# A vision tower on one core: the Mamba scan with its drive formed on TensorE, the expert loop in lots of four groups of 128, three shared slices and the gate weights ahead of the loop

## The edit

The scan: B is no longer broadcast by DMA. dtx and the rows of B are transposed once on TensorE; ScalarE scales the identity by a column of B (`b_diag`), and TensorE's product of dtxT and `b_diag` is the drive, in one of four PSUM banks, from which VectorE scans. VectorE also multiplies by C, which GpSimd did. The loop over states is unrolled.

The experts: an expert's two groups are 128 and 64 slots, all computed as 128. A turn takes four groups, with four buffers of weights, rows and results; the number of groups is rounded up to four. The product up of one group is followed by the product down of the group before it. The load of the down weights is cut in two, at partition 112. GpSimd scatters each group's result to a table ordered by token and choice, which six plain DMAs read back behind the loop. That table has 3200 rows, where the table of slots had 24,672, and is cleared by one DMA instead of twelve. The last three shared slices and the gate weights are computed ahead of the loop.

```diff
+SLOTS = 128
+HALVES = (SLOTS, CAP - SLOTS)
+GROUPS = NE * len(HALVES)
+LOT = 4
...
 # scan, SyncE
-                        sp.dma_start(b_all[:, k, :], bc_dram[...].broadcast_to((P, NT))).then_inc(bc_in[k], 16)
-                        sp.dma_start(c_all[:, k, :], bc_dram[...].broadcast_to((P, NT))).then_inc(bc_in[k], 16)
+                    sp.dma_start(c_all[:, n % C_SLOTS, :], c_dram[n:n + 1, :].broadcast_to((P, NT))).then_inc(c_in[n % C_SLOTS], 16)
 # scan, GpSimd
-                            pool.tensor_tensor(out_n[:, k % 2, c, :], state[:, k % 2, c, :], c_all[:, k, :], ALU.mult).then_inc(out_ready, 1)
 # scan, TensorE
+                def make_drive(j):
+                    n, c = divmod(j, MC)
+                    if c == 0:
+                        pe.wait_ge(diag_ready, n + 1)
+                    if j >= DRIVE_BANKS:
+                        pe.wait_ge(state_ready, j - DRIVE_BANKS + 1)
+                    for t in range(T):
+                        last = pe.matmul(ps[:, j % DRIVE_BANKS, t * P:(t + 1) * P], lhsT=dtxT[:, t, c, :], rhs=b_diag[:, n % 2, t, :],
+                                         start=True, stop=True)
+                    last.then_inc(drive_ready, 1)
+                for j in range(NS * MC):
+                    pe.wait_ge(out_ready, j + 1)
+                    pe.matmul(ps[:, 5 + j % MC, :], lhsT=s.ident[:, :], rhs=out_n[:, j // MC % 2, j % MC, :], start=False, stop=False,
+                              skip_group_check=True).then_inc(out_summed, 1)
+                    if j + DRIVE_BANKS < NS * MC:
+                        make_drive(j + DRIVE_BANKS)
 # scan, VectorE
-                            last = dve.tensor_tensor(drive[:, c, :], dtx[:, c, :], b_all[:, k, :], ALU.mult)
+                            last = dve.tensor_tensor_scan(state[:, n % 2, c, seq], decay[:, n % 2, c, seq],
+                                                          ps[:, (n * MC + c) % DRIVE_BANKS, seq], 0.0, ALU.mult, ALU.add)
...
+                        dve.tensor_tensor(out_n[:, n % 2, c, :], state[:, n % 2, c, :], c_all[:, n % C_SLOTS, :], ALU.mult).then_inc(out_ready, 1)
 # scan, ScalarE
+                        last = act.activation(b_diag[:, n % 2, t, :], s.ident[:, :], ACT.Identity, scale=dbcT[:, t, R + n:R + n + 1])
 # experts, SyncE
+                    for k in range(LOT):
+                        load_up(k, no[k])
+                        if k > 0:
+                            load_down(k - 1, no[k - 1])
+                    load_down(LOT - 1, no[LOT - 1])
...
+                for k in range(TOP):
+                    sp.dma_start(back[:, k, :, :], y_dram[k * NT:(k + 1) * NT, :].rearrange("(t p) d -> p t d", p=P)).then_inc(back_in[k], 16)
 # experts, GpSimd
-                for k in range(TOP):
-                    for t in range(T):
-                        pool.indirect_dma_start(out=back[:, k, t, :], ..., in_=y_dram, in_offset=...read_at[:, k, t:t + 1]...)
+                    for k in range(LOT):
+                        fetch(k, i + 1, group(i + 1, k))
+                    for k in range(LOT):
+                        if k > 0:
+                            settle(k - 1, i)
+                        put(k, i, group(i, k))
+                    settle(LOT - 1, i)
 # experts, TensorE: ahead of the loop, and its turn
+                for j in range(S_POOL, SI):
+                    shared_up(j)
+                pe.wait_ge(s_silu, SI)
...
+                    for k in range(LOT):
+                        transpose_rows(k)
+                    for k in range(LOT):
+                        up(k)
+                        if k > 0:
+                            down(k - 1)
+                    down(LOT - 1)
-                for j in range(S_POOL, SI):
-                    shared_up(j)
 # experts, VectorE, ahead of the loop
+                pick(sig_k, sig, range(1))
+                shared_hidden(S_POOL)
+                pick(sig_k, sig, range(1, 2))
+                shared_hidden(S_POOL + 1)
```

More of the change, by code:

```diff
@@ L83, in clear_table @@
 def clear_table(sp, s, zeros, cleared):
[L85 to L88, removed]
+    sp.dma_start(s.y_of_pair.rearrange("r d -> (r d)").rearrange("(p n) -> p n", p=P), zeros[:, :]).then_inc(cleared, 16)
 def ln_vector(dve, s, y, x, n, var_ready, rstd_ready):
@@ L449 @@
 PAD = KW - 1
-BC_SLOTS = 4
+C_SLOTS = 4
+DRIVE_BANKS = 4
 def mamba_stage(nc, s, a):
@@ L528, in _ @@
                 sp.wait_ge(dbc_ready, 1)
[L529 to L537, removed]
+                sp.dma_start(c_dram, dbc[R + NS:R + 2 * NS, :]).then_inc(c_stored, 16)
+                sp.wait_ge(c_stored, 16)
+                for n in range(NS):
+                    if n >= C_SLOTS:
+                        sp.wait_ge(out_ready, (n - C_SLOTS + 1) * MC)
+                    sp.dma_start(c_all[:, n % C_SLOTS, :], c_dram[n:n + 1, :].broadcast_to((P, NT))).then_inc(c_in[n % C_SLOTS], 16)
             @block.gpsimd
@@ L623, in _ @@
                     dve.drain()
-                    dve.tensor_tensor(dtx[:, c, :], dt[:, c, :], xc[:, c, :], ALU.mult)
+                    dve.tensor_tensor(dtx[:, c, :], dt[:, c, :], xc[:, c, :], ALU.mult).then_inc(dtx_ready, 1)
                     dve.tensor_scalar(soft[:, c, :], xc[:, c, :], cols[:, c, KW + 2:KW + 3], None, ALU.mult).then_inc(skip_ready, 1)
[L626 to L633, removed]
-                            last = dve.tensor_tensor(drive[:, c, :], dtx[:, c, :], b_all[:, k, :], ALU.mult)
[L635 to L646, removed]
@@ L648, in _ @@
+                dve.wait_ge(out_summed, NS * MC)
                 for c in range(MC):
@@ L688, in _ @@
                 act.wait_ge(dt_ready, MC)
[L689 to L695, removed]
+                act.wait_ge(dbcT_ready, 1)
+                for n in range(NS):
+                    if n >= 2:
+                        act.wait_ge(drive_ready, (n - 1) * MC)
+                    for t in range(T):
+                        last = act.activation(b_diag[:, n % 2, t, :], s.ident[:, :], ACT.Identity, scale=dbcT[:, t, R + n:R + n + 1])
+                    last.then_inc(diag_ready, 1)
+                    for c in range(MC):
+                        if n >= 2:
+                            act.wait_ge(state_ready, (n - 2) * MC + c + 1)
+                        act.activation(decay[:, n % 2, c, :], dt[:, c, :], ACT.Exp, scale=a_log[:, c, n:n + 1]).then_inc(decay_ready, 1)
 NI = 464
@@ L797, in moe_stage @@
[L797 to L806, removed]
@@ new lines, in moe_stage @@
+        w_d.append(w_room[0:IK, (LOT - 1) * up_size:(LOT - 1) * up_size + IN_ * D].rearrange("p (m d) -> p m d", m=IN_))
+        act_g = [sb(f"moe_act_g{k}", [IK, IN_, SLOTS]) for k in range(2)]
+        row_at = [sb(f"moe_row_at{k}", [SLOTS, 1], u32) for k in range(LOT)]
+        put_at = [sb(f"moe_put_at{k}", [SLOTS, 1], u32) for k in range(LOT)]
+        reuse = tok_here[:, :, :, :].rearrange("p k t n -> p (k t n)")
+        sizes = (IN_ * SLOTS, DC * SLOTS, D, D)
+        starts = [LOT * sum(sizes[:i]) for i in range(len(sizes))]
@@ new lines, in reused @@
+        def reused(i, k):
+            return reuse[:, starts[i] + k * sizes[i]:starts[i] + (k + 1) * sizes[i]]
+        hidT = [reused(0, k)[0:IK, :].rearrange("p (m n) -> p m n", m=IN_) for k in range(LOT)]
+        rowsT = [reused(1, k)[0:DK, :].rearrange("p (c n) -> p c n", c=DC) for k in range(LOT)]
+        rows = [reused(2, k) for k in range(LOT)]
+        y = [reused(3, k) for k in range(LOT)]
+        gu_in = [sem(f"moe_gu_in{k}") for k in range(LOT)]
+        d_in = [sem(f"moe_d_in{k}") for k in range(LOT)]
@@ new lines, in moe_stage @@
+        row_at_set = [sem(f"moe_row_at_set{k}") for k in range(LOT)]
+        rows_in = [sem(f"moe_rows_in{k}") for k in range(LOT)]
+        rows_transposed = [sem(f"moe_rows_transposed{k}") for k in range(LOT)]
+        rowsT_ready = [sem(f"moe_rowsT_ready{k}") for k in range(LOT)]
+        gu_product = [sem(f"moe_gu_product{k}") for k in range(LOT)]
+        silu_ready = [sem(f"moe_silu_ready{k}") for k in range(LOT)]
+        hid_ready = [sem(f"moe_hid_ready{k}") for k in range(LOT)]
+        y_product = [sem(f"moe_y_product{k}") for k in range(LOT)]
@@ L818, in moe_stage @@
+        y_ready = [sem(f"moe_y_ready{k}") for k in range(LOT)]
+        put_at_set = sem("moe_put_at_set")
+        row_at_seen, y_seen = sem("moe_row_at_seen"), sem("moe_y_seen")
+        y_free = sem("moe_y_free")
+        y_stored = sem("moe_y_stored")
         back = tok_here
@@ new lines, in settle, with group @@
+                def settle(k, lot):
+                    pool.wait_ge(y_stored, (lot * LOT + k + 1) * 16)
+                    pool.sem_inc(y_free, 1)
+                def group(lot, k):
+                    return pool.value_load(list_g[0:1, bass.ds(LOT * lot + k, 1)], min_val=0, max_val=GROUPS)
+                for k in range(LOT):
+                    fetch(k, 0, pool.value_load(list_g[0:1, k:k + 1], min_val=0, max_val=GROUPS))
```

(28 more changed lines are left out.)

285 lines of the change are left out of this document (151 added, 134 removed).

## The program it belongs to

```python
# Mamba: 384 channels, 16 states
dA  = exp(dt[..., None] * A)
dBu = dt[..., None] * Bm[:, :, None, :] * xc[..., None]
def step(h, inputs):                       # scan over the sequence
    a_t, b_t, c_t = inputs
    h = a_t * h + b_t
    return h, einsum('bdn,bn->bd', h, c_t)
...
# experts: E = 128, K = 6 of them per token, CAP = 192 tokens per expert, I = 464
topk_idx = top_k(sig + e_bias, K)[1]
topk_w   = 2.5 * normalised(sig at topk_idx)
xb    = x[token_buf].reshape(E, CAP, H)
g, u  = split(einsum('ech,ehf->ecf', xb, W_gate_up))
yb    = einsum('eci,eih->ech', silu(g) * u, W_down) * w_buf
routed = zeros.at[token_buf].add(yb)
shared = silu(x @ Wsg) * (x @ Wsu) @ Wsd
return routed + shared
```

## Baseline

| what | before |
|---|---|
| median of three runs | 2245.2 us (2241.38 to 2249.99) |
| profiled execution, its own time | 2250.5 us, span 2248.8 us, mean granted clock 0.868 |
| TensorE, VectorE, ScalarE, GpSimd busy | 1901.5, 939.3, 846.9, 192.9 us |
| scan, 230 to 260 us | TensorE 17.4, VectorE 28.1, GpSimd 13.2 of 30 us; clock 0.71 |
| scan, 290 to 320 us | TensorE 19.9, VectorE 28.3, GpSimd 15.3 of 30 us; clock 0.61 |
| one state: from scan to scan (240.70 and 249.70 us) | 9.0 us |
| expert loop, 500 to 560 us | TensorE 43.1 of 60 us; clock 0.70; DMA share 0.45, 121 GB/s |
| expert loop, 560 to 620 us | TensorE 45.5 of 60 us; clock 0.70; DMA share 0.50, 132 GB/s |
| TensorE's wait ahead of the gate-up product (L960), whole loop | 90.7 us, 85.6 of it for the weights' DMA |
| slots known, last expert product, barrier behind the stage | 445, 822, 867 us |

### Profiler output for the unedited kernel

The page is one execution under the profiler, slowest core; times in us unless marked ns, Lnnn a source line. Parts: engine busy times, 40 slices in busy tenths (PEclk is TensorE's granted clock), DMA queues, the critical chain, the costliest instruction groups (busy, mean ns, idle before and its releaser), DMA issues. The chain is left out here.

```text
span 2248.8 us, 34041 instructions
## 1 busy us (share of the span) xinstructions
PE 1901.5 (85%) x11478; PEld 1459.0 (65%) x11478; DVE 939.3 (42%) x2265; ACT 846.9 (38%) x2237; POOL 192.9 (9%) x232
## 2 busy tenths in 40 slices
PE   6765665777777784999999999999999999999778
PEld 5442112466777663687877868686877778787667
DVE  3434996500000025535445453635445454536321
ACT  2213221100000022736456474747455464737010
POOL 0000442111111122000000000000000000000000
PEclk9776666867776686999999999999999999999867
DMA  4342221544444430000000000000000000000311
GB/s 138 156 195 59 56 56 32 142 112 124 126 119 122 119 90 23 2 1 0 0 0 1 0 0 1 0 1 0 0 0 1 0 1 0 0 1 0 84 44 49
DMA packets 64338, 104.29 MB, mean 46 GB/s; under 512 B 7334, under 2 KB 44478, under 8 KB 62718
## 3 DMA queue, kind: packets, MB, share of 16 engines
q1 hardware_dynamic: 57630, 95.51, 15.0%
q0 software_dynamic: 2368, 5.16, 0.9%
q10 hardware_dynamic: 4256, 2.80, 0.5%
HBM read 80.87 MB, written 22.60 MB: 46 GB/s over the span
## 5 line engine op out<-in xcount | busy, mean ns | idle before, releaser
L1467 ACT ACTIVATE en_prob<-ps,en_neg_max 128x256 f32<-128x256 f32 x576 | 265.5, 473 | 166.5 <-DVE en_neg_max L1551 166.5
L1376 PE MATMUL ps<-en_wr,en_big 128*128 128x192 f32 x1728 | 289.2, 327 | 0.0
L1376 PEld LDWEIGHTS ps<-en_wr,en_big 128*128 128x128 f32 x1728 | 279.9, 190 | 9.2 <-issue 9.2
L1551 DVE TENSOR_REDUCE en_neg_max<-ps 128x2 f32<-128x512 f32 x288 | 185.4, 685 | 213.9 <-PE ps L1341 213.9
L960 PE MATMUL ps<-moe_rowsT,moe_w_gu 96*116 96x96 f32 x1216 | 191.9, 339 | 90.7 <-DMA moe_w_gu<-in_moe_w_gu 85.6
L960 PEld LDWEIGHTS ps<-moe_rowsT,moe_w_gu 96*116 96x116 f32 x1216 | 185.1, 250 | 96.7 <-issue 88.0
L1307 PE MATMUL ps<-en_g_hi,en_w_s 128*128 128x512 f32 (+1 forms) x792 | 214.6, 380 | 11.7 <-ACT en_g_hi L1438 10.8
L1559 DVE TENSOR_SCALAR en_prob<-en_prob,en_row_sum 128x256 f32<-128x256 f32 x576 | 177.4, 350 | 22.2
L1341 PE MATMUL ps<-en_k,en_q 64*128 64x256 f32 x1152 | 171.6, 403 | 3.6 <-ACT en_prob L1467 2.6
L1492 ACT COPY en_probT<-ps 128x512 f32<-128x512 f32 x288 | 158.5, 619 | 0.0
L1366 PE MATMUL ps<-en_prob,en_qn 128*64 128x256 f32 x1152 | 156.1, 392 | 0.0
(11 more groups left out here) (302 smaller groups left out, 2459.6 us busy)
## 6 DMA issues: line engine op xcount, KB each, us to landing
moe_w_gu<-in_moe_w_gu SPq DMA_DIRECT2D x38, 696.0 KB, 9.6
y_of_slot<-tok_zeros SPq DMA_DIRECT2D x12, 1542.0 KB
en_big<-in_moe_w_d SPq DMA_DIRECT2D x38, 348.0 KB
sw_w<-in_sw_w SPq DMA_DIRECT2D x16, 576.0 KB, 4.4
patches<-in_patches SPq DMA_DIRECT2D x4, 1024.0 KB, 7.2
mb_b_all<-bc_rows SPq DMA_DIRECT2D x16, 256.0 KB, 3.6
mb_c_all<-bc_rows SPq DMA_DIRECT2D x16, 256.0 KB, 4.2
y_of_slot<-moe_y ACTq DMA_DIRECT2D x38, 72.0 KB, 6.0
```

Source lines behind the costliest of these rows:

```text
L1376: return pe.matmul(ps[:, 2 + t, 0:D], lhsT=src[:, c, t * P:(t + 1) * P], rhs=wr[:, lot, c, :], start=start, stop=stop)
L1467: last = act.activation(prob[u][:, i, :], ps[:, 2 + r, i * SEQ:(i + 1) * SEQ], ACT.Exp, bias=neg_max[:, u, i:i + 1], accum_out=row_sum[:, ...
L1551: dve.tensor_reduce(neg_max[:, (2 * w + r) % 6, :], ps[:, 2 + r, :].rearrange("p (i m) -> p i m", i=TB), axis=AX.X, op=ALU.max, negate=Tru ...
```

## A guess before measuring

The prediction took VectorE to set the scan's pace and TensorE to limit the expert loop. Its terms, 4 + 142 - 6 + 20 = 160 us gained, gave 2085 us, 8 in 10 between 2045 and 2145.

## Measured

Faster: a run takes 7.4% less time than it did.

The kernel after the change takes 2080.4 us, median of four runs (2075.3 to 2082.3), beside 2247.0 us for the kernel before on the same chip: a ratio of 0.9258, 95% interval 0.9231 to 0.9284. The profiled execution took 2075.3 us, its span is 2073.5 us, and the mean granted clock rose from 0.868 to 0.925.

What follows compares the result with a forecast made beforehand.

Steps and rivals of the forecast that it cites:

- Four buffers let loads run ahead, so TensorE is the limit: Expert loop: with four weight buffers loads run ahead and TensorE limits, 6.0 us a group at the high clock; 142 us gained.
- A group takes 6.2 us: Expert loop: 36 groups at 6.2 us each plus 12 us for the start, 235 us in all.
- The scan: 4 us gained: Scan: a state falls from 9.0 to 8.1 us, saving 15 us; half taken back for TensorE's clock, 4 us for transposes.
- Three shared slices ahead: 6 us lost: Ahead of the expert loop: the three shared slices, 10.5 us, mostly fill the wait for the first rows; 6 us lost.
- behind the loop 45 us become 25: Behind the expert loop, to the barrier: 45 us shrink to some 25, six plain reads replacing 24 gathers; 20 us gained.
- The strongest way to the other side: TensorE stays at the low clock: 10.9 us a group, 11 us a state, kernel some 2280 us; slower given 0.03.

## Afterwards

### Why the time came out as forecast, and the reasons only in part

Forecast 2085 us, measured 2080.4 us. The sum held by luck, since errors of both signs cancelled: the scan gained 47 us more than forecast, the expert loop with what was moved ahead of it 17 us less, the work behind the loop 13 us less, the expert stage up to the end of its slot product cost 7 us that no term had, and stages with the same or nearly the same code gave 5 us. The largest step, the expert loop, had about the right size and the wrong reason.

**The main cause.** Of the 175 us by which the profiled spans differ, 119 lie between the slots being known and the last expert product, where the loop itself fell from 366 to 244 us. What made the old loop slow was the way of the weights to the chip, in two places. First, the down weights were loaded in one piece of 116 partitions, during which the DMA share fell to 0.2 to 0.3 for microseconds on end, and the gate-up load beside it landed 9.6 us after issue. Second, SyncE issued the loads in the order gate-up, down, gate-up, down, so the second gate-up load stood, in one turn, 3.7 us in the queue behind a down load whose buffer wasn't free yet. Together they made TensorE wait 85.6 us for gate-up weights, 4.8 us on average in each of 18 turns, and run the product behind such a wait in 6.5 us at a granted clock of 0.50, where it takes 3.5 us at 1.00.

Two edits of the kernel before show it, with its two buffers, 96 slots and old scan kept. The down load cut at partition 112 alone: 2187 us, with gate-up loads landing after 5.7 us instead of 9.6. Both gate-up loads issued first, alone: 2186 us. Both together: 2084 us, against 2247 unedited, and a loop of 202 us. Each alone earns 61 to 65 us, both 163, some 37 more than the sum, and nearly as much as the whole change. Each alone leaves a wait in most turns: with the order alone TensorE waits 1.2 us for gate-up weights but 46.2 us in front of the product down, with the cut alone 33.8 us for gate-up weights. The granted clock over the loop is then 0.77 and 0.72, from 0.69. Only with both does TensorE stay busy for 95% of the loop, at 0.96, and the same products take 193 us where they took 275 (247 and 267 with one edit). From the other side, putting the down load back into one piece in the kernel after costs 48 us (2129 us). The rest of the change adds little where one of the two is missing: that loop, without the cut, took 292 us, beside 297 with the new order alone in the kernel before; and with the cut, but the old order and loads held back to two groups, 292 us beside 306 with the cut alone. The kernel after without both was not run. Why the cut helps is argued from the DMA share, not shown: no run cuts elsewhere.

**"Four buffers let loads run ahead, so TensorE is the limit": 142 us gained.** The size was near (119 us with the wait before the loop in it, where 142 less 6 for the shared slices was forecast), the reason fell. With two buffers and lots of two, cut and reordered loads give a loop 42 us shorter than the changed one. Holding the loads of the changed kernel back to two groups ahead lengthened its loop by 24.5 us (2108 us), so in its own turn the extra buffers are of use; they aren't what the gain came from. The forecast read "DMA engines half idle" off the table and did not ask why a load took 9 us while they were. The step that failed is "four buffers let loads run ahead".

**"A group takes 6.2 us."** Measured 244.0 / 36 = 6.78 us, of which TensorE is busy 5.75, close to the 6.0 us forecast, and idle 1.03, where 0.2 us was allowed. TensorE isn't the limit throughout: it idles 37.0 us in the changed loop, nearly all of it until gathered rows land (36.4 us by the waits). GpSimd's work for a turn is four gathers at some 2.1 us and four scatters at some 4.3 us, each waited for (0.2 us copy, 0.9 wait, 1.0 issue, 2.24 to landing), 26 us by that sum; TensorE needs some 21.6 us for its four groups at the high clock, 4 x (3.66 + 1.47) us and a microsecond for the transposes; a turn took 27.1 us. Moving the copies ahead of the waits took some 3 us off GpSimd's turn and 14 us off the kernel (2066 us), which agrees in part: it is less than one for one, and the interval of that ratio (0.9157 to 0.9237) touches that of the change (0.9231 to 0.9284). So the new turn, for the most part by GpSimd's chain as far as the waits show, gives back 42 us of what better loading alone brings: 28 us more idle time, and 14 us more busy time, from 128 columns instead of 96 and a lower clock, which no run parts. A chain without the waits between scatters was not tried: pending scatters would write the same spare rows at once.

**"The scan: 4 us gained."** It gained 51: a state took 5.78 us where 8.1 was forecast (3.67 of scans, 1.87 of multiplications, 0.24 of waits). The failed step took 5.65 us a state as the scans' own time. The 96 scans of the old kernel have a median of 678 ns and a longest of 1686: two of the six in the state read, which began at 242.5 and 244.7 us inside GpSimd's multiplications (242.05 to 243.61 and 244.24 to 245.80), took a microsecond more. With the second operand in PSUM the longest is 687 ns. It is the operand and not GpSimd's rest that does it, since with GpSimd multiplying again the longest was 689 ns (and that kernel took 2069 us, less than with VectorE multiplying). The Trainium skill, "SBUF — State Buffer", section "SBUF: two separate sides", gives the rule: VectorE and GpSimd share a pair of ports that one holds for a whole instruction; on VectorE's side that concerns operations in a two-port mode and, against a GpSimd operation that reads SBUF, those with both inputs in SBUF. The trace agrees with 1.69 us against 0.66. The multiplications showed it already ahead of the change (2.96 us with GpSimd at work, 1.90 without), and the forecast used that for them and not for the scans. It also took back half its saving for a low clock of TensorE; the granted clock in the scan was 1.00, up from 0.64; TensorE now works 87 of its 94 us, with the drive's products between the sums, where it worked 89 of 144. Small slips in the forecast's sums change nothing: 16 times 0.9 us is 14.4 and not 15, and six sums at 436 ns are 2.6 and not 2.7 us.

**"Three shared slices ahead: 6 us lost", "behind the loop 45 us become 25".** Their place is worth nothing: with the slices and the gate weights put back behind the loop the kernel took 2078 us, no measurable difference from 2080. Ahead of the loop they fill the wait for the first four gathers; behind it they would have filled the wait for the last four scatters. That wait is why the end shrank by 7 us and not by 20: VectorE stands for 21.6 us until the table is read back, and the last scatter is issued 14 us after the last expert product.

**Not forecast: the slot product, 8 us.** It makes 96 matmuls in both kernels, in 11.75 us before and 19.68 after. In stretches at a granted clock of 1.00 one takes some 107 ns before (81 in 8.7 us) and 194 after (80 in 15.5 us). Its weights now alternate between 128 and 64 columns, where all were 96 wide. From 385 to 390 us, with a DMA share of 0.01, the pace is the same, so the loads beside it aren't the cause. No run takes this apart.

**The strongest way to the other side**, TensorE at the low clock and 2280 us (by its own terms nearer 2290), did not come: the granted clock was 0.87 in the loop and 1.00 in the scan.

The remainder, +0.8, -1.3 and -4.8 us, lies in stages whose code is unchanged or nearly so, and was not followed up.

### What to carry to other kernels

When an engine waits for a load while the DMA engines are half idle, look at the load's neighbours before adding buffers: how many partitions each has, and which load stands in front of which in the issuing queue. Issue first what is free first, and try a cut of a load with a partition count like 116, here into 112 and 4. Two causes that each leave a wait in every turn hide each other: behind the wait that stays TensorE still ran at the lower clock (0.77 and 0.72 over the loop with one edit, 0.96 with both). So test them together as well as alone; and before using an instruction's duration as its own cost, look at the shortest and the longest of its kind.

### What the runs showed of the hardware that was not expected

- In the loop before, a load of 116 partitions (348 KB) slows a load of 96 partitions (696 KB) issued next to it: from 5.7 to 9.6 us to landing, with nothing changed but the cut into 112 and 4. In the changed kernel, the same cut keeps gathered rows from coming late: TensorE waits 36.4 us for them with it, 78.5 without.
- With cut and reordered loads the loop moved 217 GB/s at a DMA share of 0.88, where it had moved 120 at 0.45.
- A scan of 256 elements on 128 partitions takes 0.66 us and up to 1.69 us beside a GpSimd multiplication, if both its inputs lie in SBUF; with one in PSUM it takes at most 0.69 us.
- Matmuls whose weights alternate between 128 and 64 columns took some 194 ns each at a granted clock of 1.00, where those with weights of 96 columns took 107; no run shows that the alternation is the cause.
- A scatter of 128 rows by GpSimd that is waited for takes 4.3 us from one to the next, of which 2.24 us are until it has landed.
